# Float8 attention: who takes the attention outputs out of their bank, and in how many steps they are clamped

## What was changed

The two instructions of each half that read the outputs from the bank, multiply them by the reciprocal of the smoothing scale and write bfloat16 move from VectorE to ScalarE (as Copy activations with a scale); they no longer clamp at +448. ScalarE writes them to `taken`, two buffers in the upper half of `c.xn`. The first step of `to_fp8` on VectorE, which clamped at -448, now clamps both ways in the same instruction and reads `taken`. `ex` moves from the arena to `c.xn[:, 1]`. On ScalarE the taking stands right behind a softmax, and ahead of the inverse deviation of the next head. VectorE's rounding waits for `o_read`; `cat_ready` begins with a credit of 2.

```diff
--- before.py
+++ after.py
@@ -2550,7 +2550,8 @@
     p, pT = room.take(2, 4, P), room.take(2, 4, P)
     neg, tot = room.take(2, 4), room.take(2, 4)
     raw = room.take(GT, dt=BF16)
-    ex = room.take(GT, dt=BF16)
+    ex = c.xn[:, 1, :].bitcast(BF16)
+    taken = c.xn[:, 2:4, :].bitcast(BF16)
     step = c.xn[:, 0, :].bitcast(BF16)
     cat = c.xs[:, :, :].rearrange("p (h a) (b l) -> p h (a b) l", h=2, b=2)
     weights = c.weights(
@@ -2704,7 +2705,7 @@
 
                 def project(n, h):
                     m = 2 * n + h
-                    pe.wait_ge(s["cat_ready"], g * S2 + m + 1)
+                    pe.wait_ge(s["cat_ready"], g * S2 + m + 3)
                     for i in range(2):
                         for q in range(PER):
                             first = n == 0 and i == 0 and q == 0
@@ -2816,6 +2817,18 @@
                                                     accum_out=tot[:, m % 2, j:j + 1])
                     last.then_inc(s["p_ready"], 1)
 
+                def take_outputs(n, h):
+                    m = 2 * n + h
+                    act.wait_ge(s["o_ps"], g * S2 + m + 1)
+                    act.wait_ge(s["cat_ready"], g * S2 + m + 1)
+                    c.alone(act)
+                    for q in range(PER):
+                        last = nc.scalar.activation(
+                            taken[:, m % 2, :].rearrange("p (i q l) -> p i q l", i=2, q=PER)[:, :, q, :],
+                            c.bank[4 + m % 2][:, :].rearrange("p (i q l) -> p i q l", i=2, q=PER)[:, :, q, :],
+                            ACT.Copy, scale=rsm[:, PER * n + q:PER * n + q + 1])
+                    last.then_inc(s["o_read"], 1)
+
                 def copy_turned(n, h):
                     m = 2 * n + h
                     act.wait_ge(s["pt_ps"], g * S2 + m + 1)
@@ -2834,6 +2847,8 @@
                         square(g, n, 1)
                     if b:
                         softmax(n - 1, 0)
+                    if d:
+                        take_outputs(n - 2, 1)
                     if a:
                         inverse_deviation(n, 0)
                         act.wait_ge(s["v_ps"], g * UNITS + n + 1)
@@ -2848,6 +2863,7 @@
                         square(g, n, 2)
                     if b:
                         softmax(n - 1, 1)
+                        take_outputs(n - 1, 0)
                     if a:
                         inverse_deviation(n, 2)
                 if ahead is not None:
@@ -2869,6 +2885,7 @@
             dve.sem_inc(s["cols_ps"], 1)
             dve.sem_inc(s["o_read"], 2)
             dve.sem_inc(s["cat_used"], 2)
+            dve.sem_inc(s["cat_ready"], 2)
             with dve.Fori(0, NG) as g:
                 for i in range(GB):
                     last = nc.vector.bn_stats(c.stats[:, i, :], c.x[:, bass.ds(g * GB + i, 1), :]
@@ -2903,13 +2920,13 @@
             dve.sem_inc(s["fold_ready"], 1)
             link.restart()
 
-            def to_fp8(dst):
-
-
-
-
-
-                link.after(ts(raw, raw, -FP8_MAX, None, ALU.max))
+            def to_fp8(dst, src):
+
+
+
+
+
+                link.after(ts(raw, src, -FP8_MAX, FP8_MAX, ALU.max, ALU.min))
                 link.after(ts(ex.bitcast(I16), raw.bitcast(I16), 0x7F80, None, ALU.bitwise_and))
                 link.after(ts(step, ex, SMALLEST, STEP, ALU.max, ALU.mult))
                 link.after(tt(raw, raw, step, ALU.add))
@@ -2919,7 +2936,7 @@
 
                 link.after(ts(raw, c.xT[:, k, bass.ds(g * GT, GT)], rin[:, j, k:k + 1], FP8_MAX,
                               ALU.mult, ALU.min))
-                link.after(to_fp8(xq[:, j, k, :]))
+                link.after(to_fp8(xq[:, j, k, :], raw))
 
             SELF = [(j, k) for j in (0, 2, 3) for k in range(DC)]
             dve.wait_ge(s["cols"], NG + 1)
@@ -2984,28 +3001,19 @@
                     link.after(nc.vector.reciprocal(tm, tm))
                     tt(pm, pm, tm.unsqueeze(2).to_broadcast([P, 4, P]), ALU.mult).then_inc(s["pn_ready"], 1)
 
-                def take_outputs(n, h):
-                    m = 2 * n + h
-                    dve.wait_ge(s["o_ps"], g * S2 + m + 1)
-                    dve.wait_ge(s["cat_used"], g * S2 + m + 1)
-                    for q in range(PER):
-                        last = ts(raw.rearrange("p (i q l) -> p i q l", i=2, q=PER)[:, :, q, :],
-                                  c.bank[4 + m % 2][:, :].rearrange("p (i q l) -> p i q l", i=2, q=PER)[:, :, q, :],
-                                  rsm[:, PER * n + q:PER * n + q + 1], FP8_MAX, ALU.mult, ALU.min)
-                    last.then_inc(s["o_read"], 1)
-                    dve.wait_ge(s["o_read"], g * S2 + m + 3)
-
                 def quantise(n, h):
                     m = 2 * n + h
-                    to_fp8(cat[:, h, :, :].rearrange("p j l -> p (j l)")).then_inc(s["cat_ready"], 1)
-                    dve.wait_ge(s["cat_ready"], g * S2 + m + 1)
+                    dve.wait_ge(s["o_read"], g * S2 + m + 3)
+                    dve.wait_ge(s["cat_used"], g * S2 + m + 1)
+                    c.alone(dve)
+                    to_fp8(cat[:, h, :, :].rearrange("p j l -> p (j l)"), taken[:, m % 2, :])\
+                        .then_inc(s["cat_ready"], 1)
+                    dve.wait_ge(s["cat_ready"], g * S2 + m + 3)
 
                 for n in range(UNITS + 2):
                     a, b, d = n < UNITS, 1 <= n <= UNITS, n >= 2
                     if b:
                         biggest(n - 1, 0)
-                    if d:
-                        take_outputs(n - 2, 1)
                     if b:
                         normalise(n - 1, 0)
                     if a:
@@ -3016,7 +3024,6 @@
                         finish(n, 1)
                     if b:
                         biggest(n - 1, 1)
-                        take_outputs(n - 1, 0)
                         normalise(n - 1, 1)
                     if a:
                         finish(n, 2)
```

## What the kernel has to compute

```python
def _div_clamp_fp8(x, scale):
    y = jnp.clip(x.astype(jnp.float32) / scale, -FP8_MAX, FP8_MAX)   # 448
    y = y.astype(jnp.bfloat16).astype(jnp.float32)
    return _fp8_roundtrip(y)
...
ln_out = _ln(hidden_states, ln_w, ln_b)
q = _fp8_linear_pertensor(ln_out, wq, wq_scale, q_in_scale)   # then _ln by head; k the same
v = _fp8_linear_pertensor(ln_out, wv, wv_scale, v_in_scale)
core = _gqa(q, k, v)          # softmax(q k / sqrt(d)) v
...
xout = _gqa(qx, kx, vx)       # the same against the context
cat = jnp.concatenate([core, xout], axis=-1)
catq = _div_clamp_fp8(cat, proj_smooth)
return jnp.einsum('bsi,oi->bso', catq, wproj) * (proj_in_scale * proj_w_scale)
```

## The kernel as it stood

| what | value |
|---|---|
| median of 3 runs | 5089.03 us |
| profiled execution, its own time | 5089.48 us |
| span of the profile | 5087.7 us |
| busy over the span: PE, DVE, ACT | 4132.8, 2673.7, 1563.2 us |
| steady part of this sublayer, 1240 to 2440 us (1200 us): PE busy | 1111.9 us |
| the same, DVE busy | 868.4 us |
| the same, ACT busy | 627.4 us |
| granted TensorE clock in four stretches of it | 0.99, 0.98, 0.99, 0.99 |

### Profiler output for the unedited kernel

How to read it: one execution, slowest core, us unless ns; L and a number is a source line. 1 busy time by engine, 2 the same in 40 slices (tenths; PEclk the granted TensorE clock), 3 DMA queues, 4 the chain that set the end, 5 groups by cost and what they waited for, 6 DMA issues and landing times. The chain is left out here.

```text
span 5087.7 us, 49927 instructions
## 1 busy us (share of the span) xinstructions
PE 4132.8 (81%) x15142; PEld 2475.4 (49%) x15158; DVE 2673.7 (53%) x5807; ACT 1563.2 (31%) x3930; POOL 216.9 (4%) x254
## 2 busy tenths in 40 slices
PE   6751966656989989899799756999788888699998
PEld 4430522223656656566455333554444445455555
DVE  4458168887767767677323575555233422322222
ACT  3321122225545545455111122454122311111111
POOL 0000000001000000000100000000000000200000
PEclk8875877777999999999799877898888777799999
DMA  1000010000000000000000000000000020000000
GB/s 48 0 17 0 8 67 0 0 24 10 1 1 1 1 1 1 1 34 17 22 0 0 17 0 19 1 0 0 10 13 0 0 87 0 0 0 0 0 0 17
DMA packets 9734, 53.19 MB, mean 10 GB/s; under 512 B 4165, under 2 KB 4566, under 8 KB 7130
## 3 DMA queue, kind: packets, MB, share of 16 engines
q1 hardware_dynamic: 9418, 48.97, 2.5%
q10 hardware_dynamic: 144, 2.10, 0.1%
HBM read 48.97 MB, written 2.10 MB: 10 GB/s over the span
## 5 line engine op out<-in xcount | busy, mean ns | idle before, releaser
L458 PE MATMUL bank<-x_cols,arena 128*128 (+1 forms) x1600 | 724.9, 596 | 28.4 <-ACT x_cols L252 12.5
L526 DVE TENSOR_TENSOR arena<-arena,bank 128x512 f32<-128x512 f32 x176 | 121.1, 688 | 672.9 <-PE bank L474 645.9
L458 PEld LDWEIGHTS bank<-x_cols,arena 128*128 128x128 f32 x1600 | 304.0, 191 | 339.1 <-issue 314.2
L497 ACT ACTIVATE arena<-bank 128x512 f32<-128x512 f32 x200 | 119.5, 597 | 955.9 <-PE bank L462 844.3
L2642 PE MATMUL bank<-arena 128*128 128x512 f32 x768 | 366.8, 600 | 48.4 <-DVE arena L2946 26.9
L474 PE MATMUL bank<-arena 128*128 128x256 f32 x1600 | 375.5, 379 | 0.0
L474 PEld LDWEIGHTS bank<-arena 128*128 128x128 f32 x1600 | 302.9, 190 | 100.3 <-issue 63.2
L1128 PE MATMUL bank<-arena,ident 128*128 128x512 f32 x256 | 167.4, 788 | 138.8 <-DVE arena L1278 138.8
L2711 PE MATMUL bank<-arena,xs 128*128 128x256 f32 x1024 | 245.4, 382 | 3.6 <-DVE xs L2916 3.6
L2814 ACT ACTIVATE arena<-bank,arena 128x128 f32<-128x128 f32 x512 | 181.0, 366 | 195.3 <-DVE arena L2976 195.3
L2652 PE MATMUL bank<-arena 128*128 128x512 f32 x384 | 203.4, 612 | 45.5 <-ACT arena L2803 35.2
(11 more groups left out here) (420 smaller groups left out, 7397.1 us busy)
## 6 DMA issues: line engine op xcount, KB each, us to landing
arena<-in_L1x_wproj SPq DMA_DIRECT2D x1, 4096.0 KB, 13.6
arena<-in_L_wg SPq DMA_DIRECT2D x1, 3584.0 KB
arena<-in_L_wu SPq DMA_DIRECT2D x1, 3584.0 KB
arena<-in_L_wd SPq DMA_DIRECT2D x1, 3584.0 KB
arena<-in_L_w SPq DMA_DIRECT2D x3, 768.0 KB
arena<-in_ctx ACTq DMA_DIRECT2D x1, 2048.0 KB, 13.0
x_rows<-in_x SPq DMA_DIRECT2D x1, 2048.0 KB, 12.9
arena<-in_L_ffn_proj SPq DMA_DIRECT2D x2, 1024.0 KB
```

Source lines behind the costliest of these rows:

```text
L458: last = nc.tensor.matmul(c.bank[bank + j % 2][:, :], weight[:, k, lo:lo + P], c.xT[:, k, bass.ds(g * GT, GT)], start=k == 0, stop=k == DC ...
L497: nc.scalar.activation(a[:, j % 2, :], c.bank[j % 2][:, :], activation)\
L526: link.after(nc.vector.tensor_tensor(au[:, j % 2, :], a[:, j % 2, :], c.bank[2 + j % 2][:, :], ALU.mult))
```

## Timing with the edit

New time over old: 1.0169, so slower.

The kernel after takes 5174.42 us (median of 4 runs, 5170.45 to 5175.81), the kernel before 5089.17 us: the ratio is 1.0169, 95% interval 1.0151 to 1.0186. The change costs 85 us. The profiled execution took 5175.81 us, its span is 5174.1 us.

What follows compares the result with a forecast made beforehand. TensorE sets the pace, released just in time by ScalarE; delays of 1.05 and 1.4 us over 32 units of each kind give 34 + 45 = 79 us, partly absorbed to 71 us: 5160 us, range 5112 to 5188 us.

Steps and rivals of the forecast that it cites:

- 0.7 us on ScalarE's chain: Behind each softmax, ahead of the logarithm TensorE waits for: two added 128x256 activations add about 0.7 us.
- 440 ns for one activation: On ScalarE: one 128x256 activation should last about 440 ns, between 366 ns at 128 elements and 598 ns at 512.
- VectorE's relief: Two instructions fewer per half on VectorE, ahead of a reciprocal that waits 89.2 us for the softmax anyway: brings little.
- The part that VectorE's shorter queue was to absorb: Some of the 79 us of delays is absorbed where VectorE gets its queue done earlier, leaving 71 us.
- The rival that VectorE's queue delays the maxima: 32 units with input rounding: 1.7 us less VectorE work ends TensorE's 1.04 us wait; about 5056 us; faster 7%.
- The two delays of a unit: Variance matmul and finished head's projection: 0.7 plus 0.35 us without input rounding, 1.4 us with it; 34 + 45 us.
- The missing slack: Variance matmul without input rounding: logarithm ends 1326.00, matmul starts 1326.14, no idle time, so the full 0.7 us counts.

## Looking back

### Why the prediction was right, and which term it lacked

**The direction and the cause were right.** The prediction put the cost into 0.7 us on ScalarE's chain, ahead of the logarithm that TensorE waits for. The change costs 85 us (5089.17 to 5174.42 us), and that place is the main cause: with the two activations moved behind the inverse deviation, all else as in the change, the kernel took 5085.13 us, and the kernel before with two such activations added at the changed place, and VectorE's work left as it was, took 5182.2 us. The pair holds the logarithm back by 0.71 us in the trace, and TensorE's wait for it, in the units in which VectorE also rounds input columns, grew from 1.06 to 2.07 us on average.

The Trainium skill, page "ScalarE: Activation LUTs", section "What ACT_TABLE_LOAD costs", gives an activation 186 ns and 0.833 ns per element, 93 ns more for each operand that is one value per partition, and lets back-to-back ones overlap by 93 ns. For 256 elements with such a scale that is 492 ns, an estimate by that page; the trace has 488 ns, and agrees. The overlap in the trace is larger, about 130 ns, and the measurement decides.

The prediction had 440 ns for one activation, between the sizes that it read, and an overlap of 0.1 us. Measured are 488 ns and 0.13 us, and the two misses cancel: two activations of 0.488 us less 0.13 us each make the 0.71 us that the pair costs, where 0.7 us were predicted.

**That VectorE's relief brings little was right.** The prediction reasoned that the work taken off VectorE lies ahead of a wait for ScalarE's softmax. With VectorE's two instructions left out and nothing added the kernel took 5091.08 us, 1.0012 of before, and VectorE's wait for the softmax grew from 89.2 to 197.2 us. The part that VectorE's shorter queue was to absorb, for which the prediction went from 79 down to 71 us, was not there: the sublayer took 1206 us against 1207 us. The rival that VectorE's queue delays the maxima (about 5056 us) fell. The queue does delay them in units with input rounding: the maximum starts 2.54 to 2.94 us behind the scores there, and 1.16 us in most other units. But with the two instructions left out these delays did not shrink (2.54 to 3.04 us). The work that was taken away stood where VectorE waited for ScalarE anyway, not between the finished head and the maximum.

**The two delays of a unit were near, in other shares.** A unit has two pairs of added activations. One stands ahead of the logarithm that the variance matmul waits for, the other ahead of the logarithm for the unit's last head, which the next projection waits for. Without input rounding the prediction had 0.7 us for the first, with no slack, and 0.35 us for the second, 1.05 us; measured are 0.49 and 0.42 us, 0.91 us together. The kernel with the first pair alone on ScalarE took 5118.23 us: its steps grew by 0.49 us without input rounding and by 0.70 us with it, and the next projection came no later.

The missing slack was read from an untypical unit. Its maximum started 1.51 us after the scores, while most of its kind had 1.16 us, and so its logarithm ended 0.14 us before the matmul; in the next unit it ends 0.43 us before. VectorE was idle ahead of that late maximum; what held it stays open. With input rounding 1.4 us were predicted, 0.7 and 0.7. Measured are 1.43 us: 1.01 at the variance matmul, to which part of the other pair's delay is passed on, and 0.42 at the projection.

**A term was missing: TensorE's clock.** The prediction gave TensorE's clock nothing in its sum. The waits were 79 us in it and measured 66 us in the regular steps, with 5 us more where one group of tokens follows another. The rest of the sublayer's 95 us is 24 us of clock. With both halves moved TensorE waits 1.95 to 2.34 us for the logarithm in each unit with input rounding, and in 14 of 32 such steps it is slow behind the wait: such a step is 1.69 us longer than another with the same wait. In one of them the granted clock falls from 1.00 to 0.50, the lower of its two levels (0.83 on average over 10 us), and eight matmuls take 3.16 instead of 1.89 us. Before, the same waits were 0.93 to 1.33 us, and no step was slow; with the activations moved behind the inverse deviation they were 0.92 to 1.32 us, and again none was. The Trainium skill, page "TensorE: Matmul & The Clock Gate", section "Part 1: The HAM clock gate (the "warmup" mystery)", says that the engine has two states, 1.2 and 2.4 GHz, and that its activity sets which; the trace agrees, with a granted clock of 0.50 from 1294 to 1296 us, and 0.338 us there for a weight load that otherwise takes 0.189.

**That 5174 us lie so near to 5160 us is partly luck.** The 71 us of the prediction are what the waits came to (66 and 5 us), but only because waits that were too long by 8 us and an absorption of 8 us that was not there cancel. The 24 us of clock that it lacked are partly hidden, since the sublayers with unchanged code came out 8 us shorter in the profile after.

### What to carry to other kernels

Moving work to an engine that is busy half of the time (ScalarE: 627.4 of 1200 us here) is free only if it stands where that engine waits. Before the change ScalarE had 1.06 us and 1.71 us of idle time one place later in its order, and none ahead of the logarithm. With the activations in the one place the kernel took 5174.42 us, in the other 5085.13 us. Before work is taken off an engine, look at what the engine waits for right behind it: if that wait is long, the work taken away turns into wait. And a slack must be read from several units, not from one.

### What the runs showed of the hardware

- A wait of about 2 us in the midst of dense matmuls can cost more than itself: 1.69 us each time, in 14 of 32 cases with waits of 1.95 to 2.34 us (both pairs moved), in 9 of 32 with 2.02 to 2.41 us (two activations added in each half, nothing taken away), in 3 of 32 with 1.64 to 2.04 us (one pair moved), and in none of 96 with 0.92 to 1.43 us (the kernel before, the one with the activations a place later, the one with VectorE's two left out). The length of the wait does not tell which of them; what does stays open.
- A pair of activations holds up what follows by less than its two durations: one lasts 488 ns, and each instruction starts about 0.13 us before the one ahead is over, so the pair costs 0.71 us.
- VectorE's clamp takes as long with both bounds as with one (290 ns for 128x512 bfloat16, before and after).
- The profiled time of sublayers with unchanged code moved by up to 11 us against the kernel before: 10 us longer with VectorE's two instructions left out, 11 us shorter with one pair moved. A difference of 3 us here says nothing unless the sublayer's own steps show it.
